# A seven-product attention and feed-forward layer on eight cores: weight sums kept in SBUF, a new order of products, loads and statistics

**Trace summary.** How to read it: one execution, slowest core, us unless ns; L and a number is a source line. 1 busy time by engine, 2 the same in 40 slices (tenths; PEclk the granted TensorE clock), 3 DMA queues, 4 the chain that set the end, 5 groups by cost and what they waited for, 6 DMA issues and landing times.

```text
span 1919.7 us, 21560 instructions; the slowest of 8 cores (1892.0 to 1919.7 us)
## 1 busy us (share of the span) xinstructions
PE 1740.3 (91%) x7688; PEld 1437.2 (75%) x7688; DVE 1071.6 (56%) x1006; ACT 594.9 (31%) x680; POOL 0.2 (0%) x4
## 2 busy tenths in 40 slices
PE   1999997999999799968798899999977999999994
PEld 1887886888878588856676788888866887887773
DVE  1366654536665455555664542376656545666675
ACT  1322222232222225423223445422224252222332
POOL 0000000000000000000000000000000000000000
PEclk9999898999899899978899999999988999999997
DMA  8259748635874875567746564487444533774462
GB/s 264 91 165 267 229 142 305 205 132 164 262 231 145 289 245 179 182 221 230 222 135 203 168 210 160 135 258 255 143 153 153 188 110 110 230 215 159 153 209 109
DMA packets 124312, 365.94 MB, mean 191 GB/s; under 512 B 10416, under 2 KB 43312, under 8 KB 119984
## 3 DMA queue, kind: packets, MB, share of 16 engines
q1 hardware_dynamic: 124208, 364.57, 58.4%
HBM read 289.03 MB, written 75.50 MB: 190 GB/s over the span
## 4 chain that ended last, share of the span: by engine, by line
PE 63%; DMA 20%; DVE 7%; issue 3%; ACT 3%; SPq 2%; DVEq 2%; ACTq 0%
PE PS L432 57%; DMA t<-WR 9%; DVE WH L789 2%; DMA MISC<-k_rows 2%; DMA WR<-wq 2%; PE PS L478 2%; DMA MISC<-v_rows 2%; DVE AC L802 2%; DMA RB<-rb 2%; PE PS L441 2%; DMA WR<-wk 2%; PE PS L506 1%; ACT WH L590 1%; PE PS L450 1%; DMA MISC<-xrows 1%
## 5 line engine op out<-in xcount | busy, mean ns | idle before, releaser
L432 PE MATMUL PS<-WH,SR 128*128 128x512 f32 x4032 | 964.5, 400 | 26.4 <-DVE WH L789 26.3
L432 PEld LDWEIGHTS PS<-WH,SR 128*128 128x128 f32 x4032 | 776.8, 194 | 192.5 <-issue 33.1
L432 PE MATMUL PS<-SR,WH 128*128 128x512 f32 x2688 | 648.4, 406 | 70.5 <-DMA RB<-rb 40.3
L789 DVE TENSOR_TENSOR WH<-WR,WH 128x1024 fp32r<-128x1024 f32 x280 | 342.6, 1224 | 617.0 <-ACT WH L590 616.9
L432 PEld LDWEIGHTS PS<-SR,WH 128*128 128x128 f32 x2688 | 532.1, 198 | 186.4 <-issue 75.7
L590 ACT CAST WH<-WR 128x1024 fp32r<-128x1024 f32 x280 | 293.2, 1048 | 955.2 <-PE PS L432 873.0
L784 DVE TENSOR_TENSOR WR<-WR 128x1024 f32<-128x1024 f32 x160 | 195.2, 1220 | 148.4 <-DMA WR<-wk 56.0
L856 DVE TENSOR_TENSOR SR<-XR,SR 128x1024 fp32r<-128x1024 f32 x140 | 170.8, 1220 | 25.9 <-ACT SR L613 25.7
L802 DVE TENSOR_TENSOR AC<-PS,AC 128x2048 f32<-128x2048 f32 x80 | 181.0, 2283 | 5.3 <-PE PS L506 5.3
L613 ACT CAST SR<-XR 128x1024 fp32r<-128x1024 f32 x140 | 146.6, 1047 | 71.6 <-DVE XR L841 70.7
L441 PE MATMUL PS<-MISC 128*128 128x128 f32 x256 | 39.5, 320 | 36.6 <-DMA MISC<-k_rows 36.6
(11 more groups left out here) (78 smaller groups left out, 344.6 us busy)
## 6 DMA issues: line engine op xcount, KB each, us to landing
t<-WR SPq DMA_DIRECT2D x80, 512.0 KB, 6.1
WR<-t SPq DMA_DIRECT2D x80, 512.0 KB, 5.6
WR<-wq SPq DMA_DIRECT2D x72, 512.0 KB, 5.1
WR<-wk SPq DMA_DIRECT2D x72, 512.0 KB, 4.9
WR<-wv SPq DMA_DIRECT2D x72, 512.0 KB, 5.7
WR<-wo SPq DMA_DIRECT2D x72, 512.0 KB, 4.8
WR<-bw SPq DMA_DIRECT2D x72, 512.0 KB, 4.7
XR<-xq SPq DMA_DIRECT2D x7, 2048.0 KB, 24.5
```

What stands on the lines that cost most here:

```text
L432: inst = pe.matmul(out, stat, mov, start=(first and c == 0 and n == 0), stop=(last and c == 1 and n == 2))
L789: dve.tensor_sub(wslot(w, 1).bitcast(F32R), raw(w, n_raws(w) - 1), wslot(w, 0).bitcast(F32R)).then_inc(S["w_lo"], 1)
```

**Timings so far.**

- median of 3 runs: 1905.07 us (1904.94 to 1926.4)
- the profiled execution: 1921.21 us, span 1919.7 us on its slowest core
- spans of the 8 cores in it: 1892.0 to 1919.7 us
- granted clock, cores 0 to 3 and 4 to 7: 0.958 and 0.936
- TensorE busy: 1740.3 us (91%)
- VectorE busy: 1071.6 us (56%)
- ScalarE busy: 594.9 us (31%)
- stores of the sums of weight blocks, and loads of them: 80 and 80 of 512 KB
- read and written in DRAM: 289.03 and 75.50 MB

**Task.**

```python
def _L0_attn_ref(x, Wq, Wk, Wv, Wo):
    q = (x @ Wq.T).reshape(B, S, Hh, D)          # 16 heads of 128
    k = (x @ Wk.T).reshape(B, S, Hh, D)
    v = (x @ Wv.T).reshape(B, S, Hh, D)
    scores = jnp.einsum('bshd,bsgd->bshg', q, k) / math.sqrt(D)
    attn = jax.nn.softmax(scores, axis=-1)       # heads against heads, token by token
    out = jnp.einsum('bshg,bsgd->bshd', attn, v).reshape(B, S, E)
    return out @ Wo.T
...
def _L0_ffn_ref(x, base_w, base_b, router_w, router_b, lora_A, lora_B):
    result = jnp.einsum('bsd,od->bso', x, base_w) + base_b
    ...  # gate: softmax of x @ router_w.T + router_b, top 2 of 8, normalised
    mid = jnp.einsum('nd,edr->ner', xf, lora_A)
    mid = mid * gate[:, :, None]
    lora_out = jnp.einsum('ner,erd->nd', mid, lora_B)
    return result + SCALING * lora_out.reshape(b, s, d_out)
...
x = _layernorm(x + _L0_attn_ref(x, ...), axis=-1)      # x: (1, 8192, 2048), float32
x = _layernorm(x + _L0_ffn_ref(x, ...), axis=-1)
```

**Patch.** The seven products get a new order, with both halves of some of them apart. The two stored sums are now formed in SBUF from the sum that is there and one loaded block, in buffers of their own (TW); each weight block comes by a ring of four, and the splits of activations have four buffers in place of five. Query and key rows are stored in the layout in which they are read. Scores are computed for two tokens in a 32x32 matmul. The evictions of a half product go in two halves. The first loads are cut in halves, the first activations are loaded from ScalarE's queue, the constants come later, and 22 matmuls of zeros run ahead of the first product. In the last matrix the lower rows' and upper rows' order is reversed, three of four low-rank products are done in rounded parts, the bias is added to partial sums, statistics are taken by quarters or in parts, and the last half product is done bank by bank. The diff is cut to its core.

```diff
-TWO_RAWS = (P5, P6, P7, P4)
-STORED = (P5, P6)
-
-RAWS = {P1: [(0, 0)], P2: [(1, 0)], P5: [(0, 0), (0, 1)], P6: ["t1", (1, 1)],
-        P3: [(1, 1)], P7: [(0, 1), (1, 1)], P4: ["t2", (1, 0)]}
...
+FIRST_ROWS_EARLY = [(P1, 0), (P1, 1), (P2, 0), (P2, 1), (P5, 0), (P6, 0), (P4, 0), (P5, 1),
+                    (P6, 1), (P3, 0), (P3, 1), (P4, 1), (P7, 0), (P7, 1)]
+LAST_ROWS_EARLY = [(P1, 0), (P1, 1), (P2, 0), (P2, 1), (P5, 0), (P6, 0), (P4, 0), (P5, 1),
+                   (P6, 1), (P4, 1), (P7, 0), (P7, 1), (P3, 0), (P3, 1)]
+ORDER = {MQ: FIRST_ROWS_EARLY, MK: FIRST_ROWS_EARLY, MV: FIRST_ROWS_EARLY,
+         MO: LAST_ROWS_EARLY, MF: LAST_ROWS_EARLY}
+
+
+RING = {P1: (0, 0), P2: (1, 0), P5: (0, 1), P6: (1, 1), P4: (1, 0), P3: (1, 1), P7: (1, 1)}
+TRAW = {P5: (0, 0), P7: (0, 1)}
+SUMMED = (P5, P6, P4, P7)
+
+SHARED = (P1, P2, P3, P7)
+
+
+BESIDE = {}
+for b in range(16):
...
+NWARM = 22
...
         def slot(x, low):
-            b = (x % NSLOT) * 2048 + low * 1024
+            b = (x % 4) * 2048 + low * 1024
             return SR[:, b:b + 1024]
 
         def wslot(w, low):
             b = (w % 2) * 2048 + low * 1024
-            return WH[:, b:b + 1024]
-
-        def raw(w, r):
-            k = raw_no[w, r] % NRAW
-            return WR[:, k * 1024:(k + 1) * 1024]
...
+        def ring(w):
+            return WR[:, (w % 4) * 1024:(w % 4 + 1) * 1024]
+
+        def tsum(w):
+            return TW[:, (w % 4) * 1024:(w % 4 + 1) * 1024]
+
+        def w_source(w):
+
+            return tsum(w) if prod(w // 4) in SUMMED else ring(w)
...
+            def load_weights(w):
                 f, s = w // 4, w % 4
-                m, q = f // NPH, f % 2
-                for r, what in enumerate(RAWS[prod(f)]):
-                    n = raw_no[w, r]
-                    k = n % NRAW
-                    if n >= NRAW:
-                        w0, r0 = raw_pair[n - NRAW]
-                        sync.wait_ge(S["w_lo"], w0 + 1)
-                        if r0 == 1 and w0 in store_no:
-                            sync.wait_ge(S[f"tst{k}"], 16 * store_no[w0])
-                    if what in ("t1", "t2"):
-
-                        ws = ((m * NPH + 2 * (P5 if what == "t1" else P6) + q) * 4) + s
-                        sync.wait_ge(S[f"tst{raw_no[ws, 1] % NRAW}"], 16 * store_no[ws])
-                        src = (d_t1 if what == "t1" else d_t2)[m][q, s]
+                m, q, pi = f // NPH, cols(f), prod(f)
+                if w >= 4:
+                    if prod(f - 1) in SUMMED:
+                        sync.wait_ge(S["w_sum"], pre[w - 4])
                     else:
-                        src = d_w[m][what[0], what[1], q, s]
-                    sync.dma_start(out=WR[:, k * 1024:(k + 1) * 1024],
-                                   in_=src).then_inc(S[f"raw{k}"], 16)
-
-            def store_sum(w):
-                f, s = w // 4, w % 4
-                dst = (d_t1 if prod(f) == P5 else d_t2)[f // NPH][f % 2, s]
-                sync.wait_ge(S["w_sum"], pre[w])
-                sync.dma_start(out=dst, in_=raw(w, 1)).then_inc(
-                    S[f"tst{raw_no[w, 1] % NRAW}"], 16)
-
...
+            def store_quadrants(m, ph):
+                q = ORDER[m][ph][1]
+                for z, i, l in stored(m, ph):
+                    sync.wait_ge(S["ev_dve"], evicted_dve(m * NPH + ph))
+                    if m < MV:
+                        dst = d_qk[m][i * 8:(i + 1) * 8, :, l * 2 + q, :].rearrange(
+                            "b p c -> p b c")
+                        src = acc(z, q).rearrange("p (b c) -> p b c", b=8)
+                    else:
+                        dst = d_v[i * 512:(i + 1) * 512,
+                                  l * 1024 + q * 512:l * 1024 + (q + 1) * 512].rearrange(
+                            "(b p) e -> p b e", p=128)
+                        src = acc(z, q).rearrange("p (b e) -> p b e", b=4)
+                    sync.dma_start(out=dst, in_=src).then_inc(S[f"pst{z}{q}"], 16)
+
...
-                               ).then_inc(S["xt_ld"], 16)
+                if n >= 3:
+                    sync.wait_ge(S["ln_std"], {3: 1, 4: 2, 5: 3, 6: 5, 7: 6}[n])
+                sync.dma_start(out=XT[n], in_=d_xr[first_token(n):first_token(n) + 128, :]
+                               ).then_inc(S[f"xt{n}"], 16)
...
+                sync.wait_ge(S["act_nrm"], n - 7)
+                sync.dma_start(out=d_out[first_token(n):first_token(n) + 128, :].rearrange(
+                    "p (a e) -> p a e", a=4), in_=rows(n)).then_inc(S[f"out{n - 8}"], 16)
+
+
+            for h, sw in ((0, "half_w"), (1, "raw0")):
+                c = slice(h * 512, h * 512 + 512)
+                sync.dma_start(out=ring(0)[:, c], in_=d_w[MQ][0, 0, 0, 0][:, c]
+                               ).then_inc(S[sw], 16)
+            for w in range(1, 4):
+                load_weights(w)
             for t in range(NPAIR):
                 f, s = t // 4, t % 4
...
-            def scores(b, ib):
+            def scores(b, bk):
                 pe.wait_ge(S["q_arr"], b + 1)
                 pe.wait_ge(S["k_ld"], 16 * (b + 1))
                 kv = KT.rearrange("p (g t h) -> p t g h", g=4, h=4)
                 for u in range(8):
-                    inst = pe.matmul(PS[:, ib * 512 + u * 128:ib * 512 + (u + 1) * 128],
-                                     QS[:, u * 128:(u + 1) * 128], kv[:, 8 * u:8 * u + 8],
-                                     start=(u % 4 == 0), stop=(u % 4 == 3))
+                    for d in range(4):
+
+                        o, t = bk * 512 + u * 32, 8 * u + 2 * d
+                        inst = pe.matmul(PS[32 * d:32 * d + 32, o:o + 32],
+                                         QS[:, 16 * t:16 * t + 32], kv[:, t:t + 2],
+                                         start=(u == 0), stop=(u == 7))
                 inst.then_inc(S["score"], 1)
 
...
+            def low_rank_out(f, banks=range(4)):
+
+                pi, q = prod(f), cols(f)
+                cc = slice(q * 512, (q + 1) * 512)
                 if pi == P2:
+                    pe.wait_ge(S["gt_out"], 1)
                     pe.wait_ge(S["lb0_ld"], 16)
-                    lb = LB_L0
-                elif pi == P4:
-                    pe.wait_ge(S["lb_diff"], 1)
-                    lb = LB_D
-                else:
-                    pe.wait_ge(S["lb1_ld"], 16)
-                    lb = LB_L1
-                for tb in range(4):
-                    inst = pe.matmul(bank(4 * q + tb), mid[:, tb * 128:(tb + 1) * 128],
-                                     lb[:, q * 512:(q + 1) * 512], start=False, stop=True)
+                    for tb in banks:
+                        inst = pe.matmul(bank(4 * (f % 2) + tb),
+                                         MIDT[0][:, tb * 128:(tb + 1) * 128], LB_L0[:, cc],
+                                         start=False, stop=True)
+                    return inst
+
+                mh, ml = MID_PARTS[0 if pi == P3 else 1]
+                lh, ll = LD_PARTS if pi == P4 else L1_PARTS
+                pe.wait_ge(S["mid_lo"], 2 if pi == P3 else 1)
+                pe.wait_ge(S["lb_lo"], 1 if pi == P4 else 2)
+                for tb in banks:
+                    jj = slice(tb * 128, (tb + 1) * 128)
+                    for stat, mov in ((mh, lh), (mh, ll), (ml, lh)):
+                        inst = pe.matmul(bank(4 * (f % 2) + tb), stat[:, jj], mov[:, cc],
+                                         start=False,
+                                         stop=f < 5 * NPH - 1 and stat is ml)
                 return inst
...
+            pe.wait_ge(S["zeros"], 1)
+            z = wslot(1, 1)[:, 0:512].bitcast(F32R)
+            for k in range(NWARM):
+                inst = pe.matmul(bank(4 + k % 4), z[:, 0:128], z, start=True, stop=True)
+            inst.then_inc(S["warm"], 1)
...
+                    continue
+                if t == 0:
+
+                    pe.wait_ge(S["half_whi"], 1)
+                    pe.wait_ge(S["half_xhi"], 1)
+                    for j in range(4):
+                        unit(m, t, j, True, False, (0,), (0,))
+                    pe.wait_ge(S["half_wlo"], 1)
+                    pe.wait_ge(S["half_xlo"], 1)
+                    for j in range(4):
+                        unit(m, t, j, False, False, (0,), (1, 2))
                 pe.wait_ge(S["w_lo"], t + 1)
-                pe.wait_ge(S["s_lo"], (t // 8) * 4 + s + 1)
+                pe.wait_ge(S["s_lo"], 4 * group_of[f] + s + 1)
                 lora = m == MF and prod(f) in (P2, P3, P7, P4)
                 for j in range(4):
-                    inst = unit(m, t, j, s == 0, s == 3 and not lora)
+                    inst = unit(m, t, j, s == 0, s == 3 and not lora, (1,) if t == 0 else (0, 1))
                     if j < 3:
                         beside(m, ph, s * 4 + j)
                 if lora and s == 3:
-                    inst = low_rank_out(ph)
+                    inst = low_rank_out(f)
                 inst.then_inc(S["mm"], 1)
```

(209 more changed lines are left out.)

1017 lines of the change are left out of this document (570 added, 447 removed).

**Predicted.** The prediction took TensorE to bound the kernel, with idle stretches. Five terms (start 30, key and value rows 40, weight splits 45, end 18, clock 30), 163 us, from 1905 gave 1742; predicted 1740 us, range 1700 to 1795.

**Effect.** The kernel now needs 12.0% less time.

The changed kernel took 1672.13 us (median of 4 runs, 1671.08 to 1692.75), against medians of 1905.07 us for the kernel before ahead of it and 1915.74 us in the runs beside it. The ratio is 0.8803, with a 95% interval from 0.8688 to 0.8918: faster by 12%. In some runs of either kernel part of the cores are granted a lower clock and take longer; the ratios leave the worst of these out, while the medians are over all runs. The forecast was 1740 us, with 1700 as its lower end.

A forecast was written before the change was run, and what follows sets the result against it.

The forecast's parts named there:

- Start: TensorE's 40.3 us wait at the start: constants moved out and first loads halved, work from about 10 us, 30 us less.
- Key and value rows: TensorE's waits for key and value rows: layouts, earlier loads and later first use hide 40 of 52 us.
- Waits for weight splits: TensorE's weight-split waits: 160 transfers of 512 KB go, weight and row splits are reordered, 45 of 56 us saved.
- End: Kernel's end: split statistics and a last half product bank by bank cut some 28 us to 10, saving 18 us.
- Clock: TensorE's clock falls where it waits, 0.82 against 0.95 in a full stretch; 30 us gained over several stretches.
- Scores: The narrower score matmuls on TensorE move only a few us, left at zero in the sum.
- The low-rank part: The rounded low-rank part moves only a few us, left at zero in the sum.
- The case for a slower kernel: P5, P6 and P4 split activations again, 200 pieces instead of 140; every cast exposed costs 209 us, giving 1951 us.
- The four terms for idle time: TensorE's waits: start 30 us, key and value rows 40, weight splits 45, end 18.

The follow-up runs named there:

- the other four experiments: Changed kernel with stored sums' traffic put back (median 1699.46 us) or scores as 128x128 (1686.00); kernel before without stored sums (1810.12) or without only their stores (1872.24).

**Why the prediction was wrong.**

The main cause of the result is that TensorE no longer stands still. In a second profile of the kernel before, six of the eight cores were never granted the clock of 0.81 that all cores of the first profile had for a time; the slowest of the six is called the quiet core here. It was idle for 210.6 of 1908.7 us; in the changed kernel the idle time is 22.9 of 1671.4. That is 187.7 of the 237.3 us between the two spans, four fifths; the other 49.6 us are busy time. Twelve pauses put into the changed kernel, 172.0 us in all, brought 198.1 us back on a core that was never at 0.81, so a pause of some 14 us cost its length and 2.2 us more.

The forecast subtracted five terms, 163 us in all, from the time before. Point by point, with the forecast's term first:

- **Start, 30 us by starting at about 10 us.** Right: the first product starts at 9.25 us instead of 40.3, and waits once more for 2.7 us, so 28 us. TensorE's idle time in that part fell by more, 35.7 us (40.3 to 4.6 in the first 20 us), because 22 matmuls of zeros, 7.5 us, fill it. What those do for the clock was not taken apart.
- **Key and value rows, 40 of 52 us.** Mis-sized. None of it is left. The first profile showed 52.2 us, the quiet core 60.7.
- **Waits for weight splits, 45 of 56 us.** Mis-sized for the same reason: 56.3 in the first profile and 77.5 on the quiet core, against 8.6 now, so 47.7 or 68.9 us. I took the waits of one core in one execution for the most that could be won, and kept back a fifth of each for new waits; neither was so.
- **End, 18 us.** Right: the last 40 us of the kernel before had 12.0 us of matmuls, so 28 without, and now there are 12.0, so 16 us.
- **Clock, 30 us.** Too small against the profile that it was read from, where the main products' busy time was 63.8 us longer (1612.9 against 1549.1) for the same matmuls. I compared a stretch at 0.82 with a full one at 0.95 and took 0.95 for the level that returns; it went to 1.00, and a full stretch gained too, from 427 matmuls to 443. But 41.5 of those 63.8 us went with the 0.81 level: on the quiet core the same groups were 22.3 us longer (950.3 + 621.1 = 1571.4 to 1549.1). With 6.9 and 5.4 us in the 128x128 matmuls of the scores and of the weighted values (38.0 to 31.1, and 36.5 to 31.1 us), the lower clock cost the quiet core 34.6 us. That the 30 us lie near this is luck, since they were worked out from the other levels.
- **Scores, zero.** Wrong. Their group fell from 39.5 us to 12.2, and with the scores put back as 128x128 matmuls alone the changed kernel took 1686.0 us in place of 1672.1: 14 us. The low-rank part is as small as was said: its group fell from 14.4 + 7.2 + 7.2 = 28.8 us to 12.0 + 7.2 + 5.8 = 25.0.
- **The case for a slower kernel, 209 us of exposed casts.** It did not come. With 199 casts of 1048 ns ScalarE is busy for 38% of the span, and no wait of TensorE is for one of them.

The step that failed is the sum, "I subtract those five terms, 163 us": the medians differ by 232.9 us. Three of its entries were too small, and against the quiet core they account for most of the missing 70 us: key and value rows (40 for 60.7), weight splits (45 for 68.9), and the scores, put at zero for 14. The four terms for idle time made 133 us and measured 156.5 us against the profile that they were read from, 187.7 against the quiet core. The clock term of 30 and the zero for the scores stand against 91.8 and 49.6 us of busy time in the same two comparisons. Start and end came out 2 us short of their terms each, and could not make up for it; the time fell 28 us below the range.

One reason behind a term was also off. The forecast gave the gain in weight splits to the 160 transfers that go. In the kernel before, leaving out the stored sums with their stores, loads and additions did bring 101.5 us (1810.1 us), and leaving out the stores alone 34.4 us (1872.2 us). These 101.5 us were not only waits for weight splits: between the quiet core and the slowest core without stored sums, those waits fell by 42.5 us (77.5 to 35.0), those for key and value rows by 35.2 (60.7 to 25.5), and the busy time by 20.3 (1698.1 to 1677.8). But with all 160 transfers put back into the changed kernel, waits for weight splits stayed at 8.5 us, 13.2 us of waits for key rows came, and the cores at full clock took some 16 us longer. So the bytes by themselves were not what TensorE waited for. What fits all of these runs is the second load of each of these steps, which went through the buffers that all loads shared and was issued when one came free; in the changed kernel, with buffers of their own, as many loads land in time, and VectorE's 160 sums delay nothing. That is argued and not shown: which part of the new arrangement does most of this (the separate buffers, the order of products, the place of the loads) was not taken apart.

On the clock after a pause the trace can be set beside a page. After an added pause 15 matmuls took 391 ns each on average, and later ones 222 ns. The Trainium skill, TensorE: Matmul & The Clock Gate, Part 1, What's actually happening, has the array at 1.2 GHz after idleness and at 2.4 GHz once it is busy. The trace agrees.

**What to carry to other kernels.**

Idle time of the bounding engine, read from one core of one execution, can be too low to bound a gain when its clock was held back at the time; compare it with a core whose clock was full. Add some 2 us to each pause that goes (measured here for pauses of 14 us). A lower clock in a stretch without waits need not belong to the kernel: here a second profile had none of the 0.81 level on six of eight cores. Price small groups of matmuls too when the engine will be busy for 99% of the span, as 14 us came from one of them. And before traffic is blamed for a wait, ask whether the load had a buffer to land in: stored sums that cost 100 us through shared buffers cost some 16 in the new arrangement, where they have their own.

**What the runs showed of the hardware.**

- In the profiled run of the changed kernel all eight cores ran dense matmuls for the whole span at a mean granted clock of 0.995 to 0.997, at 443 matmuls of 128x512 in 100 us, 226 ns each. In its slowest run (1692.75 us) cores 0, 1, 6 and 7 had 0.978 to 0.979, and the others 0.996 to 0.997.
- A third level of the clock beside 1.2 and 2.4 GHz, 0.81 of full speed, came and went on some cores and not on others: on all eight in the first profile of the kernel before (87 us in all on core 0, 380 on core 7), on cores 0 and 1 in its second (some 150 us each), on cores 6 and 7 in the run with pauses (from about 22 us on), and on none in the profiles of the changed kernel and of the other four experiments. At that level 345 matmuls took 90.00 us, 261 ns each, against 226 ns on core 0 in the same 90 us. What sets it off stays open. The Trainium skill, TensorE: Matmul & The Clock Gate, Part 1, Seeing it yourself, has a peak-current limiter that takes a whole die to 13/16 of the clock once three cores of it run dense matmuls, and holds it while the load lasts. The level agrees (0.81). The rest does not in these profiles, and the measurement decides: all cores of a die were busy, and none of them was held back, or only two, or, in the first profile of the kernel before, all four but in stretches of 3 to 26 us. One run without a profile looks like a whole die (2111.18 us with the pauses): cores 4 to 7 at a mean clock of 0.79 to 0.80, cores 0 to 3 at 0.945 to 0.947.
- 1,024 matmuls of 128x32 by 32 took 12.2 us of TensorE's busy time where 256 of 128x128 took 31.1 us at the same clock, and 14 us of the 18.9 between them showed in the kernel's time.
